# A graph layer's per-node dense stage run chunk by chunk inside the edge loop

## The edit

The dense stage as a stage of its own is gone. The body of the edge loop now has 8 groups, and from its fourth turn on it also runs one dense chunk, of 64 nodes for each of two sets, on the accumulator's columns of three bodies earlier. The first matmuls of the chunk stand ahead of an edge layer in the body's second pair of groups, its polynomial on VectorE after the fifth group, its output matmuls ahead of an edge layer in the fourth pair. The last two chunks run behind the loop. Scale sums are taken per chunk: `bn_stats` for o0, a squared sum for o1. A result `o_all` is kept in SBUF in place of `x`; `x` is loaded again in five parts for the finish pass. Indices and harmonics are streamed by half bodies, and the ScalarE copies of indices are gone. At the end of a pass the gather semaphores are reset too. In the finish pass, now without loops, ScalarE takes the root of tile g-1 and then the results of tile g-1; before it took the root of tile g and then the results of tile g-1. One pass over the edges is extended to two if some group's window starts below the chunk already taken.

```diff
+UN = 8
+LAG = 3
+NC = UN * 8
+ITERATIONS = USED // UN
...
-        x_all = sb("x_all", [P, COMP, HALF])
+        o_all = sb("o_all", [P, COMP, NTILES * P])
...
-            act.dma_start(sh_all[:, :, :], sh).then_inc(sh_loaded, 16)
...
+                    cols = bass.ds(i * (UN * G) + h * HALF_TILES, tiles)
+                    sp.dma_start(idx_t[:, h, 0:tiles], src[:, cols]).then_inc(idx_loaded[h], 16)
+                    sp.dma_start(sh_t[:, h, 0:tiles, :], sh[:, cols, :]).then_inc(sh_loaded[h], 16)
...
-                def restage(i, b):
-                    act.wait_ge(gathered[b], earlier + (i + 1) * (16 * G))
-                    stage(i + 1, b)
...
+                def copy_sums(j, complete):
+                    act.wait_ge(added, complete)
...
+                    nc.scalar.activation(sums[:, :, :], acc[:, :, bass.ds(j * (2 * NC), 2 * NC)], ACT.Identity)\
+                      .then_inc(sums_copied, 1)
+                def copy_a(j, last=False):
+                    act.wait_ge(a_ready, j + 1)
...
+                    nc.scalar.activation(a[:, :, :].rearrange("p (h m) n -> p m h n", m=2), linear_ps(last), ACT.Identity)\
+                      .then_inc(a_copied, 1)
+                def polynomials(j):
+                    act.wait_ge(a_copied, j + 1)
+                    nc.scalar.activation(sq[:, :, :], a[:, :, :], ACT.Square).then_inc(squares, 1)
+                    for n, wc in enumerate((wc0, wc1)):
+                        last = nc.scalar.activation(line[:, n, :], a[:, 0, :], ACT.Identity,
+                                                    bias=wc[:, 0:1], scale=wc[:, 1:2])
+                    last.then_inc(lines, 1)
+                def copy_o(j, last=False):
+                    act.wait_ge(o_ready, j + 1)
+                    nc.scalar.activation(
+                        o_all[:, :, bass.ds(j * NC, NC)].rearrange("p (h m) n -> p m h n", m=2),
+                        output_ps(last), ACT.Identity).then_inc(o_copied, 1)
+                def measure_o1(j):
+                    act.wait_ge(o_copied, j + 1)
+                    nc.scalar.activation(junk[:, :, :], o_all[:, 1:COMP, bass.ds(j * NC, NC)], ACT.Square,
+                                         accum_out=o1_squares[:, bass.ds(j, 1)]).then_inc(o_measured, 1)
+                def step(i, pp):
...
+                    dense = not first(i, LAG)
...
+                    hidden(p + 1, ring, 0)
+                    if dense and pp == 1:
+                        act.wait_ge(mlp_product, p * 3 + 5)
+                        copy_a(i - LAG)
+                    hidden(p + 1, ring, 1)
                     if not first(g):
+                        move(g - 1, 1)
+                    if dense and pp == 1:
+                        polynomials(i - LAG)
+                    if dense and pp == 3:
+                        act.wait_ge(mlp_product, p * 3 + 6)
+                        copy_o(i - LAG)
+                    hidden(p + 1, ring, 2)
+                    move(g, 0)
+                    if dense and pp == 0:
+                        copy_sums(i - LAG, i * UN)
+                    if dense and pp == 3:
+                        measure_o1(i - LAG)
...
+                def poly_start(j):
+                    dve.wait_ge(squares, j + 1)
+                    nc.vector.tensor_tensor(vv[:, :], sq[:, 1], sq[:, 2], ALU.add).then_inc(poly, 1)
+                    dve.wait_ge(lines, j + 1)
+                    nc.vector.scalar_tensor_tensor(q[:, 0], sq[:, 0], wc0[:, 3:4], line[:, 0], ALU.mult, ALU.add)
+                    nc.vector.scalar_tensor_tensor(q[:, 1], sq[:, 0], wc1[:, 2:3], line[:, 1], ALU.mult, ALU.add)
+                    dve.wait_ge(poly, j * 4 + 1)
+                    nc.vector.tensor_tensor(vv[:, :], vv[:, :], sq[:, 3], ALU.add).then_inc(poly, 1)
+                def poly_middle(j):
+                    dve.wait_ge(poly, j * 4 + 2)
+                    nc.vector.scalar_tensor_tensor(q[:, 0], vv[:, :], wc0[:, 4:5], q[:, 0], ALU.mult, ALU.add)
+                    nc.vector.scalar_tensor_tensor(q[:, 1], vv[:, :], wc1[:, 3:4], q[:, 1], ALU.mult, ALU.add)\
+                      .then_inc(poly, 1)
+                def poly_end(j):
+                    dve.wait_ge(poly, j * 4 + 3)
+                    nc.vector.tensor_tensor(q[:, 0], a[:, 0], q[:, 0], ALU.mult).then_inc(poly, 1)
+                    if not first(j):
+                        dve.wait_ge(o_ready, j)
+                    nc.vector.tensor_tensor(basis[:, 1:COMP, :], a[:, 1:COMP, :],
+                                            q[:, 1].unsqueeze(1).broadcast_to([P, 3, NC]), ALU.mult)
+                    dve.wait_ge(poly, j * 4 + 4)
+                    nc.vector.scalar_tensor_tensor(basis[:, 0, :], vv[:, :], wc0[:, 2:3], q[:, 0], ALU.mult, ALU.add)\
+                      .then_inc(b_ready, 1)
+                def measure_o0(j, rows=slice(0, P), nodes=NC):
+                    dve.wait_ge(o_copied, j + 1)
+                    nc.vector.bn_stats(o0_stats[rows, bass.ds(j, 1), :].rearrange("p a s -> p (a s)"),
+                                       o_all[rows, 0, bass.ds(j * NC, nodes)])
...
+                        if not first(i, LAG):
+                            if b == 4:
+                                poly_start(i - LAG)
+                                poly_middle(i - LAG)
+                                poly_end(i - LAG)
+                            if b == 7:
+                                measure_o0(i - LAG)
...
+                def linear(j, last=False):
+                    pe.wait_ge(sums_copied, j + 1)
...
+                    o = linear_ps(last)
+                    for h in range(2):
+                        for s in range(2):
+                            for m in range(2):
+                                weight = (LIN1_LO if h else LIN0_LO, LIN1_HI)[m]
+                                done = nc.tensor.matmul(o[halves[s], m, h, :], wts[halves[m], weight, 0:C],
+                                                        sums[halves[m], h, s * NC:(s + 1) * NC],
+                                                        start=True, stop=True)
+                    done.then_inc(a_ready, 1)
+                def outputs(j, last=False):
+                    pe.wait_ge(b_ready, j + 1)
...
+                    o = output_ps(last)
+                    for h in range(2):
+                        for m in range(2):
+                            k = 2 * h + m
+                            for s in range(2):
+                                nc.tensor.matmul(o[halves[s], m, h, :], wts[halves[s], SC1D if k else SC0D, halves[s]],
+                                                 x_t[halves[s], 1 if last else 0, k, :], start=True, stop=False)
+                            for s in range(2):
+                                done = nc.tensor.matmul(o[halves[s], m, h, :],
+                                                        wts[halves[s], WB1D if k else WB0D, halves[s]],
+                                                        basis[halves[s], k, :], start=False, stop=True)
+                    done.then_inc(o_ready, 1)
...
+                def step(i, pp):
...
+                    dense = not first(i, LAG)
...
+                    layers_ahead(p + 1, ring, 0)
+                    radial(p, pp % 2, 0)
+                    layer_wait(p + 1, ring, 1)
+                    if dense and pp == 1:
+                        linear(i - LAG)
+                    layer(p + 1, ring, 1)
                     if not first(g):
+                        folding(g - 2, 0)
+                        segment_sum(g - 1, 2 * pp - 1 if pp else UN - 1)
+                    layer_wait(p + 1, ring, 2)
+                    if dense and pp == 3:
+                        outputs(i - LAG)
+                        pe.wait_ge(o_ready, i - LAG + 1)
+                        pe.sem_inc(tile_gate, 1)
+                    layer(p + 1, ring, 2)
+                    radial(p, pp % 2, 1)
                     if not first(g):
+                        folding(g - 1, 1)
+                    segment_sum(g, 2 * pp)
...
+        nc.gpsimd.dma_reset(range(gathered[0].num, gathered[-1].num + 1))
+        for s in [*gathered, *per_pass]:
             nc.gpsimd.sem_clear(s)
...
-def dense_phase(nc, wts, wc0, wc1, x_all, o_all, sums, acc, sem):
...
-            for lo, n in ((0, HALF), (C, N - HALF)):
-                nc.scalar.activation(junk[lo:lo + C, 0:n], o_all[lo:lo + C, 0, 0:n], ACT.Square,
-                                     bias=stat[lo:lo + C, MEAN_NEG:MEAN_NEG + 1],
-                                     accum_out=part[lo:lo + C, 2:3]).then_inc(act_step, 1)
...
+            for g in range(3):
+                scale(g)
+            for g in range(NTILES):
+                if g:
+                    root(g - 1)
+                if g + 3 < NTILES:
+                    scale(g + 3)
+                if g:
+                    results(g - 1)
+            root(NTILES - 1)
+            results(NTILES - 1)
```

(280 more changed lines are left out.)

563 lines of the change are left out of this document (204 added, 359 removed).

## The computation

```
up0, up1 = h0 @ W_up0, h1 @ W_up1                       # per node
r   = silu(silu(silu(edge_rbf @ M1) @ M2) @ M3)         # per edge
tpw = (r @ M4).reshape(-1, 4, C)
x0, x1 = up0[snd], up1[snd]                             # rows gathered by edge
m0e = tpw[:,0]*x0*sh0 + tpw[:,3]*dot(x1, sh1)/sqrt(3)
m1e = tpw[:,1]*x0*sh1 + tpw[:,2]*x1*sh0
msg = segment_sum(m0e, m1e by rcv)                      # per node
A0, A1 = msg0 @ W_lin0, msg1 @ W_lin1                   # the dense stage begins
vv = sum(A1*A1)
B0 = Wc0[:,0]*A0 + Wc0[:,1]*A0*A0 + Wc0[:,2]*vv + Wc0[:,3]*A0**3 + Wc0[:,4]*A0*vv
B1 = (Wc1[:,0] + Wc1[:,1]*A0 + Wc1[:,2]*A0*A0 + Wc1[:,3]*vv) * A1
o0, o1 = B0 @ WB0 + h0 @ Wsc0, B1 @ WB1 + h1 @ Wsc1     # the dense stage ends
n0 = (o0 - mean(o0)) * rsqrt(var(o0) + eps) * gamma0 + beta0     # over all nodes
n1 = o1 * rsqrt(mean(sum(o1*o1)/3) + eps) * gamma1               # over all nodes
out = layernorm(x + [n0, n1])                           # per node
```

## Where the time went without the edit

| | |
|---|---|
| median of 3 runs | 2212.08 us |
| the profiled execution: its own time, its span | 2212.2 us, 2210.1 us |
| GpSimd busy | 1557.5 us (70%) |
| TensorE matmul busy | 1733.3 us (78%) |
| VectorE busy | 1515.3 us (69%) |
| ScalarE busy | 686.3 us (31%) |
| mean granted TensorE clock | 0.948 of full speed |

### Profiler output for the unedited kernel

The page is one execution under the profiler, slowest core; times in us unless marked ns, Lnnn a source line. Parts: engine busy times, 40 slices in busy tenths (PEclk is TensorE's granted clock), DMA queues, the critical chain, the costliest instruction groups (busy, mean ns, idle before and its releaser), DMA issues. The chain is left out here.

```text
span 2210.1 us, 69563 instructions
## 1 busy us (share of the span) xinstructions
PE 1733.3 (78%) x25025; PEld 1222.5 (55%) x25025; DVE 1515.3 (69%) x2769; ACT 686.3 (31%) x1659; POOL 1557.5 (70%) x1688
## 2 busy tenths in 40 slices
PE   5887877788777778787777887777878777787795
PEld 5555555555555555555555555555555555555583
DVE  4766666676666666666666666666767666676577
ACT  3232222232222222222222232322222222222378
POOL 4777777777777777777777777777777777777202
PEclk8999999899999999999999999999999999999895
DMA  9333333433333334333433433333343333333103
GB/s 350 112 113 111 112 112 110 141 112 111 112 112 111 112 111 141 110 112 111 113 111 112 141 112 111 112 112 111 112 141 112 110 112 111 113 111 110 41 1 116
DMA packets 118831, 256.41 MB, mean 116 GB/s; under 512 B 31394, under 2 KB 63740, under 8 KB 118172
## 3 DMA queue, kind: packets, MB, share of 16 engines
q0 software_dynamic: 78496, 211.81, 33.3%
q1 hardware_dynamic: 38732, 34.48, 4.7%
q10 hardware_dynamic: 1584, 9.86, 1.1%
HBM read 243.08 MB, written 12.95 MB: 116 GB/s over the span
## 5 line engine op out<-in xcount | busy, mean ns | idle before, releaser
L482 POOL DMA_INDIRECT xg<-up_table,idx x1612 | 1524.3, 946 | 515.5 <-issue 486.8
L647 PE MATMUL sum_ps<-prod,shot 128*32 128x128 f32 (+1 forms) x12896 | 548.4, 312 | 417.2 <-DVE prod L546 417.2
L647 PEld LDWEIGHTS sum_ps<-prod,shot 128*32 128x32 f32 x12896 | 431.4, 112 | 462.3 <-DVE prod L546 456.4
L540 DVE TENSOR_TENSOR prod<-radial_ps,xg 128x512 f32<-128x512 f32 x403 | 278.5, 691 | 497.7 <-DMA xg<-up_table,idx 488.1
L444 ACT ACTIVATE quarters<-sum_ps 128x256 f32<-128x256 f32 x403 | 154.4, 383 | 1134.3 <-PE sum_ps L647 1129.1
L628 PE MATMUL radial_ps<-m,r 64*128 64x256 f32 x3224 | 477.6, 417 | 0.0
L546 DVE TENSOR_TENSOR prod<-radial_ps,xg 128x768 f32<-128x768 f32 x403 | 382.0, 948 | 0.0
L543 DVE TENSOR_TENSOR prod<-radial_ps,xg 128x768 f32<-128x768 f32 x403 | 382.0, 948 | 0.0
L628 PEld LDWEIGHTS radial_ps<-m,r 64*128 64x128 f32 x3224 | 289.9, 194 | 139.1 <-issue 118.3
L524 DVE TENSOR_TENSOR shot<-shared_ps,sh_all 128x512 f32<-128x512 f32 x403 | 278.9, 692 | 69.4 <-DVE shared_ps L512 42.8
L436 ACT ACTIVATE hid<-mlp_ps 128x512 f32<-128x512 f32 x404 | 241.2, 597 | 254.4 <-PE mlp_ps L612 189.6
(11 more groups left out here) (108 smaller groups left out, 577.8 us busy)
## 6 DMA issues: line engine op xcount, KB each, us to landing
xg<-up_table,idx POOLq DMA_INDIRECT x1612
rbf_t<-in_rbf SPq DMA_DIRECT2D x200, 64.0 KB
xin<-in_x_pairs SPq DMA_DIRECT2D x10, 640.0 KB, 9.0
up_table<-up_out ACTq DMA_DIRECT2D x10, 640.0 KB, 7.6
x_all<-in_x_sets SPq DMA_DIRECT2D x4, 1600.0 KB, 7.1
out<-res SPq DMA_DIRECT2D x48, 128.0 KB, 1.7
sh_all<-in_sh ACTq DMA_DIRECT2D x1, 3232.0 KB, 12.1
dst_i<-in_dst SPq DMA_DIRECT2D x1, 808.0 KB, 6.3
```

The costliest lines, as they stand in the source:

```text
L482: nc.gpsimd.indirect_dma_start(out=xg[:, b, t, :], out_offset=None, in_=up_table[:, :], in_offset=bass.IndirectOffsetOnAxis(ap=idx[:, b, t ...
L540: nc.vector.tensor_tensor(o[:, :, 0:5:4, :], rad[:, :, 0:2 * C].rearrange("p t (s c) -> p t s c", c=C), rows[:, :, 0:C].unsqueeze(2).broad ...
L647: last = nc.tensor.matmul(o, shot[:, b, tile, harmonic, :], terms, start=(tile, harmonic, quarter) in STARTS, stop=(tile, harmonic, quarte ...
```

## Timing with the edit

The edit saved 2.5% of the run time.

The changed kernel takes 2156.88 us (median of 8 runs, 2154.68 to 2157.65) against 2211.62 us (8 runs) for the kernel before: ratio 0.9752, 95% interval 0.9741 to 0.9763. The profiled execution took 2158.12 us, its span is 2156.3 us, 53.8 us shorter than before.

What follows compares the result with a forecast made beforehand. Gathers on GpSimd were taken to pace the edge loop, unchanged at 5.0 us per group. From 2212 us, 72 saved behind the loop and 12 added in the finish pass gave 2152 us, range 2136 to 2170.

Steps and rivals of the forecast that it cites:

- Gathers pace the edge loop: Edge loop: 4 gathers of 1.25 us on GpSimd set each group's pace; the loop stays at 5.0 us per group.
- The ring of gathered groups: Edge loop: four gathered groups, about 10 us deep; a stall of 2 to 3 us in one group should not reach GpSimd.
- VectorE is the next busiest engine: Edge loop: VectorE comes next after GpSimd, waiting 1.25 us in each group for gathered rows.
- its 2.5 us per body: Edge loop: ten or so short VectorE operations on 64 columns per 8-group body; ScalarE and TensorE get less.
- VectorE's wait of 10 us per body: Edge loop: VectorE's waiting for gathered rows in a body of 8 groups, set against 2.5 us of dense work.
- The stretch from the last addition to the finish pass: Behind the edge loop, from the last accumulator addition: 91 us, of which 19 us stay, saving 72 us.
- the last chunk, alone: Behind the edge loop: the last dense chunk, with nothing to overlap it, about 8 us.
- the end of the pass: Behind the edge loop: clearing of more semaphores and reset of the gather queues, about 5 us.
- the scales: Scale stage before the finish pass: without the squares of o0, about 6 us stay.
- The finish pass gives back 12 us: Finish pass: ScalarE's new order makes a cycle about 2.3 us against 1.8, 12 us more for 25 tiles.
- The 1.8 us: Finish pass before the change: time per tile, from 45 us for 25 tiles.
- The 2.3 us: Finish pass after the change: a cycle of root 0.29, reciprocal wait, next tile's vectors 0.62 and shift, two results of 0.56.

## Looking back

### Why the prediction was right, and the term it mis-sized

Forecast were 2152 us with a range of 2136 to 2170; measured were 2156.88. The main cause is that the dense stage left the tail behind the loop, which became 71.5 us shorter, while the loop kept its length, 2014 us from the first gather to the last.

- *Gathers pace the edge loop, so the dense work put into it is free.* Right. A gather took 945 ns after the change (946 before), and 801 gathers fit into 1000 us (before 800), while VectorE's wait for gathered rows fell from 246.6 to 170.4 us in that stretch. With the dense chunk done twice in the loop the kernel took 2157.1 us, the same. With three gathers per group in place of four, the changed kernel took 1894.59 us and the kernel before 1805.77 us: once gathers no longer paced the loop, the same change cost 88.8 us.
- *The ring of gathered groups is about 10 us deep, so a short stall does not reach GpSimd.* Right. By the timelines the first gather into a place of the ring began 11.0 us (median) after VectorE's last use of that place, before and after the change; the least was 6.0 us before, 8.2 after, and 6.6 with the dense chunk done twice.
- *VectorE is the next busiest engine, and ScalarE and TensorE get less dense work than its 2.5 us per body.* VectorE got 2.6 us, but the rest was misread, without consequence here. Before the change TensorE was busy 787.8 of the 1000 us and VectorE 692.4, and the rows of the dense operations sum to 2.9 us of busy time per body on ScalarE and 3.2 on TensorE. So VectorE's wait of 10 us per body overstates the room: with three gathers the kernel before took 3.99 us per group, where VectorE waited for TensorE and no more for rows, which leaves about 1.0 us per group, 8 us per body.
- *The stretch from the last addition to the finish pass shrinks from 91 to 19 us.* It shrank from 91.1 to 19.6 us. The parts were off by little: the last chunk, alone, 8.7 us (forecast 8), the end of the pass 3.4 (forecast 5), the scales 7.5 (forecast 6), of which joining the per-chunk statistics of o0 takes 2.96.
- *The finish pass gives back 12 us, because ScalarE now takes the root and the results of the same tile in one turn, of 2.3 us in place of 1.8.* The mechanism was right and the size was not: it gave back 17.0 us (45.2 to 62.2). With ScalarE's old order put back alone the kernel took 2139.57 us and its finish pass 45.4 us. What the term missed is a delay of the shift, an operation of two elements per partition, which it took at its old length: in the new order it stands beside GpSimd's addition of x, and its median is 414 ns. With that addition cut to one column it was 154 ns, the pass 5.7 us shorter and the kernel 2151.12 us. The trace before held a sign of it: the one shift that met an addition there took 437 ns, which the mean of 164 hides.
- The other 11.3 us are the round trip between the two engines, close to the forecast's 12, but that is in part luck. Both turns of the forecast were some 0.3 us too long, which cancels in their difference. The 1.8 us is the whole pass divided by 25 and so holds its start and end; from root to root it was 1.47 us (median). The 2.3 us adds up whole lengths, but in the trace an operation can begin before the one ahead has ended: two results take 1.02 us, and the next root begins 0.91 us after their start. Without the shift's delay the turn took 2.02 us; with it 2.28, which meets the 2.3 only because the missed delay makes up for that.
- *Start-up unchanged.* The first gather began at 49.13 us in place of 48.79, and the last addition was 0.7 us later. In the four variants of the changed kernel that were run the first gather began between 47.2 and 48.1 us, so a difference of this size says nothing.

The sum was 4.9 us short, about the 5.0 us by which the finish pass lost more than forecast; the other errors are near 1 us or less and nearly cancel.

### What to carry to other kernels

When one engine's issue rate sets a loop's pace and the others wait for its data, a later stage that depends only on finished parts of the loop's result can move into the loop for nothing but its last chunk. The room is what the loop would gain if the pacing engine were faster, here about 8 us per body, of which a chunk takes 3 to 4 (both from the runs with three gathers per group); the wait of one other engine, 10 us for VectorE, is only an upper bound. The room is gone when the pacing engine gets faster. Before reordering a pass shared by two engines, write out the cycle of who waits for whom: a root and its use in the same turn made turns of 2.28 us where they had taken 1.47. Read such a turn from one root to the next, as a pass divided by its tiles holds its start and end too. And operations' lengths are not constants when an order changes: look at what GpSimd does at the same moment.

### What was not expected of the hardware

A VectorE operation on 128x2 elements, the shift of the finish pass, took 414 ns (median) where its median was 154 ns before the change. In 21 of the 25 turns it began 0.07 to 0.35 us after GpSimd's addition of x and ended 0.01 to 0.03 us behind it, and took 0.41 to 0.44 us; in the last four turns, which have no addition beside it, it took 0.15 to 0.16 us. With the addition cut to one column the median was 154 ns, so shortening the addition removes the delay. The Trainium skill, page "SBUF — State Buffer", section "Who interferes with whom", states that a VectorE instruction with two inputs from SBUF contends with a GpSimd instruction that reads SBUF. The same page of the Trainium skill, section "Summary: rules for kernel authors", states that the second one to issue then blocks until the first finishes. The trace agrees: the shift reads two SBUF tiles, and in those 21 turns it ended 0.01 to 0.03 us after the addition.

The gathers showed next to none of this: with the chunk's VectorE operations done twice per body, most of them with two SBUF inputs, a gather took 947 ns in place of 945, 3 us over all 1612. What these 2 ns come from is not shown.
